# The residual add of the mixer reads the output projection from PSUM, in place of ScalarE's copy of it

**Profiler page.** The page is one execution under the profiler, slowest core; times in us unless marked ns, Lnnn a source line. Parts: engine busy times, 40 slices in busy tenths (PEclk is TensorE's granted clock), DMA queues, the critical chain, the costliest instruction groups (busy, mean ns, idle before and its releaser), DMA issues. The chain is left out here.

```text
span 825.8 us, 14385 instructions; the slowest of 8 cores (816.8 to 825.8 us)
## 1 busy us (share of the span) xinstructions
PE 650.4 (79%) x5258; PEld 511.4 (62%) x5258; DVE 601.8 (73%) x1227; ACT 369.3 (45%) x661; POOL 322.4 (39%) x275
## 2 busy tenths in 40 slices
PE   2825797969988899798988529997799786668993
PEld 2723574657766667576666427886688664447882
DVE  0679689995999959996778548786696565736555
ACT  0435475635755466654654314432478411223220
POOL 0060057535664456654687513000264322502331
PEclk9999899987988899987999757999799767769998
DMA  8200000001000000000400050000432000000000
GB/s 254 75 13 28 1 13 5 13 11 36 13 12 3 12 10 14 13 6 10 128 15 19 8 169 0 1 1 1 147 119 93 9 2 0 1 5 1 1 1 26
DMA packets 35701, 26.60 MB, mean 32 GB/s; under 512 B 18232, under 2 KB 32244, under 8 KB 35376
## 3 DMA queue, kind: packets, MB, share of 16 engines
q1 hardware_dynamic: 31360, 21.43, 8.9%
q10 hardware_dynamic: 4272, 4.26, 1.9%
HBM read 24.35 MB, written 1.31 MB: 31 GB/s over the span
## 5 line engine op out<-in xcount | busy, mean ns | idle before, releaser
L682 POOL TENSOR_TENSOR mix_decay<-mix_decay,mix_cb 128x512 f32<-128x512 f32 x128 | 170.4, 1354 | 45.6 <-ACT mix_cb L620 27.2
L736 DVE SCALAR_TENSOR_TENSOR mix_xbc<-mix_ps_proj,keep_conv_w,mix_xbc 128x512 f32<-128x512 f32 x144 | 108.0, 750 | 7.4 <-ACT mix_xbc L641 3.1
L613 ACT ACTIVATE mix_decay<-mix_ps_decay 128x1024 f32<-128x1024 f32 x64 | 65.6, 1025 | 58.9 <-PE mix_ps_decay L475 56.8
L73 PE MATMUL mix_ps_proj<-keep_x_hi,keep_w_hi 128*128 128x512 f32 x128 | 65.1, 509 | 28.6 <-PEq L67 15.6
L431 PE MATMUL mix_ps_misc<-mix_decay,mix_x_blocks 128*32 128x128 f32 x1024 | 43.3, 289 | 25.8 <-ACT all_u L658 14.3
L816 DVE TENSOR_TENSOR mix_state<-mix_state,mix_sums 64x256 f32<-64x256 f32 x64 | 45.6, 712 | 16.3 <-PE mix_ps_off L559 15.0
L74 PE MATMUL mix_ps_proj<-keep_x_lo,keep_w_hi 128*128 128x512 f32 x128 | 55.3, 432 | 0.0
L75 PE MATMUL mix_ps_proj<-keep_x_hi,keep_w_lo 128*128 128x512 f32 x128 | 55.0, 430 | 0.0
L73 PEld LDWEIGHTS mix_ps_proj<-keep_x_hi,keep_w_hi 128*128 128x128 f32 x128 | 26.8, 210 | 44.2 <-DVE mix_xbc L736 19.9
L641 ACT ACTIVATE mix_xbc<-mix_ps_proj,keep_conv_b,keep_conv_w 128x512 f32<-128x512 f32 x48 | 37.3, 777 | 36.1 <-PE mix_ps_proj L75 36.1
L696 POOL TENSOR_TENSOR mix_d_over_dt<-mix_d_over_dt,keep_d_row 128x64 f32<-128x64 f32 x16 | 5.1, 321 | 121.8 <-DVE mix_d_over_dt L800 121.8
(11 more groups left out here) (391 smaller groups left out, 1915.7 us busy)
## 6 DMA issues: line engine op xcount, KB each, us to landing
sum_gu_raw<-w_gate_up SPq DMA_DIRECT2D x8, 512.0 KB, 4.0
keep_mov<-parts_scratch SPq DMA_DIRECT2D x192, 4.0 KB
steps_w_raw<-w_projT ACTq DMA_DIRECT2D x2, 1024.0 KB, 9.1
steps_xT<-xT SPq DMA_DIRECT2D x4, 512.0 KB, 16.8
mix_x_res<-x SPq DMA_DIRECT2D x16, 128.0 KB, 2.1
sum_d_raw<-w_down SPq DMA_DIRECT2D x8, 256.0 KB, 4.3
keep_stat<-parts_scratch SPq DMA_DIRECT2D x96, 8.0 KB
mix_x_in<-xT SPq DMA_DIRECT2D x2, 512.0 KB, 4.2
```

What stands on the lines that cost most here:

```text
L73: nc.tensor.matmul(out, l_hi, r_hi, start=first, stop=False)
L613: nc.scalar.activation(decay[:, m % 2], ps_decay[:], ACT.Exp).then_inc(exp_done, 1)
L682: mm = nc.gpsimd.tensor_tensor(d4[:, t], d4[:, t], cb[:, sc % 2, g:g + 1, :].broadcast_to([P, 8, Q]), ALU.mult)
L736: mm = nc.vector.scalar_tensor_tensor(to, ps_proj[:, tile % 2], conv_w[:, j, 3 - d:4 - d], to, ALU.mult, ALU.add)
```

**Old kernel.**

- time, median of 3 runs: 833.28 us (831.4 to 834.17)
- time of the profiled execution: 827.57 us
- span of its slowest core: 825.8 us (cores 816.8 to 825.8)
- TensorE matmul busy: 650.4 us (79%)
- TensorE weight load busy: 511.4 us (62%)
- VectorE busy: 601.8 us (73%)
- ScalarE busy: 369.3 us (45%)
- GpSimd busy: 322.4 us (39%)
- busy between 250 and 300 us, in the mixer: TensorE 41.96, VectorE 41.99, ScalarE 24.59, GpSimd 24.19 us busy of 50

**Task.**

```python
yf = (y_ssm + Du).reshape(b, L, D_INNER)                       # D_INNER = 512
out = jnp.einsum('bld,ed->ble', yf * jax.nn.silu(z + z_bias), out_proj_w)
...
x = _layernorm(x + _L0_attn_ref(x, ...), axis=-1)              # 256 values to a token
```

**Modification.** ScalarE's copy is removed. VectorE adds `x_res` to the projection straight from `ps_misc` and writes `u`, in step 3 after its convolution and gating work of that step; this add now raises `out_read`, for which TensorE and the load of the next residual tokens wait. The old add in step 0 is gone, with its semaphore `res_done`.

```diff
@@ -400,7 +400,7 @@
                                 r = 70 + 8 * part
                                 sp.dma_start(stat[r:r + 8, half], rows.rearrange("c (g j) z -> (c j) g z", g=4)).then_inc(parts_in[half], 16)
                     if inside(i, 4, q, CHUNKS):
-                        wait(sp, res_done, 4 * i + q - 1)
+                        wait(sp, out_read, 4 * i + q - 1)
                         sp.dma_start(x_res[:, q % 2], ins["x"][(4 * i + q) * P:(4 * i + q + 1) * P, :]).then_inc(res_in[q % 2], 16)
 
             for i in range(-1, SPAN + 1):
@@ -653,9 +653,6 @@
                         act.wait_ge(bt_done, c + 2)
                         wait(act, st_done, 2 * (c + 1))
                         nc.scalar.activation(b_tok[:], ps_turn[:], ACT.Copy).then_inc(btok_ready, 1)
-                if inside(i, 4, q - 1, CHUNKS) and s == 3:
-                    act.wait_ge(out_done, c)
-                    nc.scalar.activation(u[:, c - 1, 0:D], ps_misc[:, 0:D], ACT.Copy).then_inc(out_read, 1)
                 if n % 16 == 2 and 2 <= n // 16 + 2 < TILES:
                     g = n // 16 + 2
                     act.wait_ge(x_raw_in, 16 * (g - 1))
@@ -774,13 +771,6 @@
                         wait(v, yt_done, c)
                         nc.vector.tensor_tensor(y[:, sl], turned, d_over_dt[:, sl, :, None].broadcast_to([P, H, HP]),
                                                 ALU.mult).then_inc(du_ready, 1)
-                if inside(i, 4, q - 2, CHUNKS) and s == 0:
-
-                    d = c - 2
-                    v.wait_ge(out_read, d + 1)
-                    v.wait_ge(res_in[d % 2], 16 * (d // 2 + 1))
-                    row = u[:, d]
-                    nc.vector.tensor_tensor(row[:, 0:D], row[:, 0:D], x_res[:, d % 2], ALU.add).then_inc(res_done, 1)
                 if n in SUMMED_AT:
 
                     k = SUMMED_AT.index(n)
@@ -789,13 +779,18 @@
                                             apply_absolute_value=True).then_inc(mags_ready, 1)
                 if inside(i, 4, q - 2, CHUNKS) and s == 1:
                     d = c - 2
-                    v.wait_ge(res_done, d + 1)
+                    v.wait_ge(out_read, d + 1)
                     nc.vector.bn_stats(bn[:], u[:, d, 0:D]).then_inc(bn_done, 1)
                 if inside(i, 4, q - 2, CHUNKS) and s == 2:
                     d = c - 2
                     v.wait_ge(bn_done, d + 1)
                     nc.vector.tensor_copy(bn_copy[:], bn[:, 0:1])
                     nc.vector.bn_aggr(u[:, d, D:ROW], bn[:]).then_inc(stat_done, 1)
+                if inside(i, 4, q - 1, CHUNKS) and s == 3:
+                    d = c - 1
+                    v.wait_ge(out_done, d + 1)
+                    v.wait_ge(res_in[d % 2], 16 * (d // 2 + 1))
+                    nc.vector.tensor_tensor(u[:, d, 0:D], ps_misc[:, 0:D], x_res[:, d % 2], ALU.add).then_inc(out_read, 1)
                 if inside(i, 4, q + 2, CHUNKS) and s == 3:
                     nc.vector.reciprocal(d_over_dt[:, q % 2], dt[:, c + 2]).then_inc(inverse_ready, 1)
                 if inside(i, 4, q + 1, CHUNKS):
```

More of the change, by code:

```diff
@@ L335, in mixer_phase @@
          du_ready, bt_done, btok_ready, cb_done, cb_ready, off_done, st_done, state_ready, reset_ready, off_read,
-         y_ready, yt_done, gated, yg_hi_ready, yg_lo_ready, out_done, res_done, bn_done, stat_done, stage_done, stage_read, out_read, inverse_ready, d_ready, mags_ready, mags_done, limits_ready) = (b.sem(n) for n in (
+         y_ready, yt_done, gated, yg_hi_ready, yg_lo_ready, out_done, bn_done, stat_done, stage_done, stage_read, out_read, inverse_ready, d_ready, mags_ready, mags_done, limits_ready) = (b.sem(n) for n in (
             "init x_hi_ready x_lo_ready proj_done begun conv_read gate_read spilt taps th_ready final spill_clear "
@@ L339, in mixer_phase @@
             "du_ready bt_done btok_ready cb_done cb_ready off_done st_done state_ready reset_ready off_read "
-            "y_ready yt_done gated yg_hi_ready yg_lo_ready out_done res_done bn_done stat_done stage_done stage_read out_read inverse_ready d_ready mags_ready mags_done limits_ready").split())
+            "y_ready yt_done gated yg_hi_ready yg_lo_ready out_done bn_done stat_done stage_done stage_read out_read inverse_ready d_ready mags_ready mags_done limits_ready").split())
         parts_in = [b.sem(f"parts_in{k}") for k in range(2)]
```

**After the run.** Change in run time: -1.0%.

| | before | after |
|---|---|---|
| time, median | 833.72 us (4 runs, 831.4 to 834.35) | 824.51 us (4 runs, 824.11 to 825.12) |
| ratio | | 0.9895, 95% interval 0.9874 to 0.9916 |
| time of the profiled execution | 827.57 us | 824.86 us |
| spans of the eight cores | 816.8 to 825.8 us | 812.1 to 823.1 us |

On another chip the changed kernel took 823.51 us where the kernel before took 831.65 us: ratio 0.9899, interval 0.9864 to 0.9935. I had forecast 2 us slower; it is about 8 to 9 us faster. The profiled execution before was 6 us faster than the median of its runs, so the two traces show less of the gain than the runs do.

A forecast was written before the change was run, and what follows sets the result against it. The prediction took TensorE and VectorE, waiting for each other in the mixer, as the bound. Gains of 4.3 us against losses up to 13.5 us, some 6.5 us absorbed, made 2 us slower: 835.5 us, between 828 and 844.

The forecast's parts named there:

- What bounds the place: In the mixer, TensorE and VectorE, both busy over four fifths of the time, wait for each other; the shared bank's reader decides.
- The vector engine's work stays the same: one add of about 0.42 us a chunk: In the mixer, VectorE still does one add a chunk, about 0.42 us, now with its source in PSUM.
- some 1.3 us each: At three chunk ends where ScalarE's gate work delays its copy, TensorE restarts earlier; with 0.4 us at the last, 4.3 gained.
- The places of forecast loss: Chunk ends where VectorE is behind, as at 155 and 230 us: TensorE restarts 2.2 and 4.8 us later; 13.5 in all.
- half be absorbed: Of up to 13.5 us lost, some 6.5 us vanish, because TensorE runs ahead there and would wait for VectorE later anyway.
- ScalarE's load: ScalarE loses sixteen copies of 0.38 us, but isn't the bound; they count only where TensorE waits for them.
- The strongest way to the other side: In the mixer, all losses are absorbed since VectorE sets the pace there, and the gains stay: 829 us.

**Why the prediction was wrong.**

In what follows the mixer is cut into sixteen intervals, one for each chunk of 128 tokens, and their lengths are means over the eight cores. "Held" is what VectorE's operations with both sources in SBUF took beyond their usual durations; in the kernel before, all 480 of those that ran more than 0.2 us over had a GpSimd operation beside them.

- **The main cause of the measured gain** has two parts. TensorE gets the shared bank back earlier at every fourth chunk, where ScalarE's copy had stood behind its gate work; and VectorE, with the old add gone from the first step of a chunk, is held less. The first was shown alone: with three copies set ahead of the gate work and nothing else changed, the kernel took 825.2 us where the kernel before took 831.7 (ratio 0.9922, interval 0.9894 to 0.995). The second was shown by putting work back: with an idle statistics instruction of 0.41 us, never held itself, in that place of the changed kernel, it took 834.3 us against 823.5, and the held time went from 36.4 to 44.1 us.
- **Where the gain lies.** The three intervals with gate work at their end fell from 83.2 to 73.5 us, 9.7 us in all; no other group fell by more than 0.7 us. Of the 9.7 us, 4.0 are less held time and 5.7 are the rest, most of it the release: the three early copies took 4.8 us off the same intervals, and the held time stayed as it was.
- **What bounds the place.** I said that TensorE and VectorE wait for each other there, and that the reader of the shared bank decides. The early copies bear that out.
- **The step that failed** is "The vector engine's work stays the same: one add of about 0.42 us a chunk", by which the old add's leaving counted for nothing. 0.42 us was the median. The sixteen old adds took 11.7 to 12.9 us on the eight cores, up to 1.53 us each; the sixteen new ones take 6.7 us, 0.427 us at most. All held time in the mixer fell by 9.0 us, from 45.7 to 36.7 us, while the rest of the mixer grew by 3.6 us, near the 2 us that I had forecast for the whole. With an idle add or the idle statistics instruction left where the old add had stood, the changed kernel took 833.8 and 834.3 us, 2.1 and 2.7 us more than the kernel before (ratios 1.0028 and 1.0022, the second not clear of 1). With one short instruction more than I had reckoned with, that is near my forecast.
- **The term that came out too small** is therefore the gain of "some 1.3 us each" in three chunks, 3.9 us, with 0.4 us at the end. The release did come 1.3 us earlier behind VectorE's product, as I said, but the three chunks gave 3.2 us each.
- **It is not the old add's own hold alone.** With the old add replaced in its place by an instruction that isn't held (the residual is then left out), the kernel gained only 0.37% (interval of the ratio 0.9929 to 0.9997), other operations were held longer, 43.2 against 40.3 us, and the three intervals rose from 83.2 to 85.2 us. With the old add moved to the end of the last step, still behind the copy, the kernel gained nothing (831.0 against 830.9 us).
- **The places of forecast loss** were right: TensorE stood idle for 2.7 us at 156 us and for 6.2 us at 230 us. I had set the losses at 13.5 us and let half be absorbed, 6.5 us. In the five intervals with such ends the kernel lost 3.5 us and in the last four 1.6 us, 5.1 us together. That is close by luck in part: without the held time, which I had not counted, they lost 7.0 and 3.1 us. With TensorE held in the same way but nothing else changed the kernel took 828.8 us against 830.9 (ratio 0.9987, interval 0.9964 to 1.001), no loss shown: what one interval lost, the next gave back, 27.0 and 24.2 us against 22.4 and 29.1. In the five intervals this kernel too had less held time, 10.1 against 14.9 us, and 4.4 us more of the rest, so how much waiting was absorbed stays open.
- **ScalarE's load.** I counted it only where TensorE waits for it. With ScalarE kept as busy by a copy that nobody waits for, the kernel took 825.3 us (ratio 0.9945, interval 0.9924 to 0.9967). The changed kernel had 0.9895 (0.9874 to 0.9916) and on another chip 0.9899 (0.9864 to 0.9935); the first interval lies clear below and the second just overlaps, so a part may hang on it. The traces show 1.0 us in the mixer, 379.2 against 378.2 us.
- **The strongest way to the other side** that I named, losses absorbed and gains kept at 829 us, was the right direction, but too small for the same reason, and the losses were not all absorbed.

What stays open is the exact split, and why a short instruction in the first step brings the held time back: it shifts what VectorE does beside GpSimd, but no run moved GpSimd's work. The parts measured alone, 0.78% for the release, 0.37% for the old add's hold and 0.13% (not clear of zero) for the later start of TensorE, sum to more than the 1.0% of the whole, so they do not simply add. The three early copies also acted unevenly: 1.4, 0.2 and 3.2 us in their three intervals. The traces explain 5.3 us in the mean of the cores and 7.1 us for the longest mixer; the profiled execution before was itself 6 us faster than the median, and I did not trace the rest of the 8 to 9 us.

**What to carry to other kernels.**

When an engine's instruction shows a maximum three times its median, look at what runs beside the long ones before taking the median as its price. A short instruction has no fixed price either: 0.41 us of work that nobody waited for, put back sixteen times, cost 10.8 us, so try the place and not only the length. When engines run in a ring, the total of a wait says little: here the wait at the changed place doubled, from 14.3 to 29.9 us, and the kernel gained 1%; measure the length of each turn of the ring, and split it by kinds of turn. A reader of a shared bank should stand ahead of work of its engine that waits for somebody else: setting three copies ahead gave 0.78%.

**What the runs showed of the hardware.**

- VectorE operations with two SBUF sources are held while GpSimd works on SBUF: all 480 that ran over 0.2 us beyond their usual duration had a GpSimd operation beside them. A short one can be held most of all: a 3-column add took 0.16 us free and up to 2.06 us held, a 256-column add 0.41 and 1.52. With one source in PSUM the tap product stayed between 0.737 and 0.756 us in 144 runs.
- Taking a held instruction away takes only part of the hold away. With the old add replaced by a statistics instruction of one source, the others with two SBUF sources were held 43.2 us beyond their medians against 40.3. In the changed kernel with an idle statistics instruction in place of an idle add they were held 44.1 against 42.5 us, and the time was the same (834.3 and 833.8 us).
- The granted clock had no clear part. In the ten intervals 2 to 11 the eight cores had 48.2 us in the mean at the lower of the two levels (1.2 GHz) before and 40.5 us after; but in the changed kernel with the idle add put back where the old add had stood it was 40.0 us, and the intervals summed to 253.7 us, against 253.1 before and 246.3 after.
